# A fused decoder layer: evictions of turned weights put ahead of norm sums, rows, router and gates at the end of the attention train

**Profiler page.** How to read it: one execution, slowest core, us unless ns; L and a number is a source line. 1 busy time by engine, 2 the same in 40 slices (tenths; PEclk the granted TensorE clock), 3 DMA queues, 4 the chain that set the end, 5 groups by cost and what they waited for, 6 DMA issues and landing times.

```text
span 316.7 us, 7206 instructions
## 1 busy us (share of the span) xinstructions
PE 280.4 (89%) x2516; PEld 193.1 (61%) x2516; DVE 214.3 (68%) x866; ACT 176.8 (56%) x519; POOL 188.7 (60%) x207
## 2 busy tenths in 40 slices
PE   2985949899999849879999999986989999999997
PEld 0874415864456724457777777876866437944496
DVE  5479999999999475575566566985783476524311
ACT  3269624478555404389989898986572535123300
POOL 3129897996983032379788778898640199128600
PEclk9999788999999978999999999996899999999999
DMA  7920000000000353877466645574200760085001
GB/s 220 288 70 1 1 1 0 4 0 0 1 0 3 81 151 119 242 235 231 143 192 180 198 145 182 170 201 96 63 0 2 205 161 0 7 239 159 0 2 33
DMA packets 28261, 31.88 MB, mean 101 GB/s; under 512 B 5632, under 2 KB 20416, under 8 KB 28224
## 3 DMA queue, kind: packets, MB, share of 16 engines
q1 hardware_dynamic: 27936, 31.34, 33.9%
q10 hardware_dynamic: 288, 0.07, 0.1%
HBM read 20.94 MB, written 10.45 MB: 99 GB/s over the span
## 4 chain that ended last, share of the span: by engine, by line
PE 56%; DVE 27%; ACT 9%; POOL 3%; issue 3%; DMA 1%; DVEq 0%; POOLq 0%
PE ps L1646 8%; PE ps L1595 6%; PE ps L1629 6%; PE ps L1631 6%; PE ps L1543 5%; DVE ps L1085 5%; PE ps L1407 5%; DVE ps L1088 5%; PE ps L1522 5%; DVE ps L1077 4%; ACT region L876 4%; PE ps L1583 4%; DVE region L1094 4%; PE ps L1563 4%; PE ps L1469 2%
## 5 line engine op out<-in xcount | busy, mean ns | idle before, releaser
L876 ACT ACTIVATE region<-region,nmax 128x120 f32<-128x120 f32 x128 | 48.8, 385 | 6.6 <-DVE nmax L1185 6.6
L641 POOL TENSOR_TENSOR region<-region,maskadd 128x480 f32<-128x480 f32 x32 | 42.0, 1333 | 13.6 <-DMA region<-rel_rows 13.6
L1595 PE MATMUL ps<-hvo,region 120*128 120x128 f32 x256 | 34.8, 286 | 5.7 <-DVE region L1208 3.7
L1595 PEld LDWEIGHTS ps<-hvo,region 120*128 120x128 f32 x256 | 31.6, 196 | 8.4 <-DVE region L1208 4.9
L676 POOL TENSOR_TENSOR region<-region,hvo 128x512 f32<-128x512 f32 x22 | 27.4, 1269 | 15.4 <-DMA hvo<-pw_rows 13.1
L1306 DVE TENSOR_TENSOR region<-hk,ps 128x512 f32<-128x512 f32 x28 | 19.2, 685 | 24.8 <-ACT hk L888 24.8
L888 ACT ACTIVATE hk<-ps 128x512 f32<-128x512 f32 x28 | 16.7, 595 | 32.9 <-PE ps L1631 32.8
L656 POOL TENSOR_TENSOR region<-region,rden 128x480 f32<-128x480 f32 x32 | 32.0, 1000 | 2.5
L1085 DVE TENSOR_REDUCE ps<-ps 128x8 f32<-128x96 f32 x128 | 33.1, 259 | 0.0
L1088 DVE TENSOR_TENSOR ps<-region,ps 128x80 f32<-128x80 f32 x128 | 30.7, 240 | 0.4 <-POOL region L564 0.3
L1077 DVE TENSOR_TENSOR ps<-region,ps 128x80 f32<-128x80 f32 x128 | 30.2, 236 | 0.0
(11 more groups left out here) (171 smaller groups left out, 546.9 us busy)
## 6 DMA issues: line engine op xcount, KB each, us to landing
rel_rows<-region SPq DMA_DIRECT2D x32, 302.0 KB, 3.1
region<-rel_rows SPq DMA_DIRECT2D x64, 120.0 KB, 3.0
hvo<-pw_rows SPq DMA_DIRECT2D x8, 256.0 KB, 5.0
region<-in_W SPq DMA_DIRECT2D x2, 512.0 KB, 4.3
hvo<-pw_rows SPq DMA_DIRECT2D x4, 224.0 KB, 4.2
hvo<-pw_rows SPq DMA_DIRECT2D x4, 192.0 KB, 4.1
hvo<-pw_rows SPq DMA_DIRECT2D x4, 160.0 KB, 4.3
xs<-in_x SPq DMA_DIRECT2D x2, 256.0 KB, 3.6
```

The costliest lines, as they stand in the source:

```text
L641: nc.gpsimd.tensor_tensor(rel[:, m % 3, half, :, :].rearrange("p k (j b) -> p k j b", b=2), rel[:, m % 3, half, :, :].rearrange("p k (j b) ...
L876: ins = nc.scalar.activation(pbuf[:, k % 4, b, :], pbuf[:, k % 4, b, :], ACT.Exp, bias=nmax[:, c:c + 1], accum_out=rsum[:, c:c + 1])
L1595: ins = nc.tensor.matmul(ps[:, Y_BANK, bl * C:(bl + 1) * C], pT[:, k % 4, bl, :], hvo[:, g * GB + bl, q, place * C:(place + 1) * C], start ...
```

**Timings so far.**

| | before |
|---|---|
| time, median of 3 runs | 316.87 us |
| time of the profiled execution | 318.48 us |
| its span | 316.7 us |
| TensorE busy | 280.4 us (89%) |
| VectorE, ScalarE, GpSimd busy | 214.3, 176.8, 188.7 us |
| TensorE in 190:200 | 10.00 of 10 us busy, granted clock 1.00 |
| TensorE in 210:215 | 3.12 of 5 us busy, granted clock 1.00 |
| TensorE in 215:220 | 3.30 of 5 us busy, granted clock 0.65 |
| TensorE in 220:225 | 5.00 of 5 us busy, granted clock 0.67 |
| TensorE in 225:240 | 13.08 of 15 us busy, granted clock 1.00 |
| TensorE in 262:317 | 52.34 of 55 us busy, granted clock 1.00 |

**Task.**

```python
x = x + attn(layernorm(x))             # delta rule scan over 128 tokens, 16 heads of 8
x = x + xattn(layernorm(x), ctx, ctx)  # 8 sequences, 128 queries, 120 keys, 16 heads of 64
x = x + ffn(layernorm(x))              # 8 experts, top 2 (softmax of 2), and a shared one
# xattn, cut:
hq, hk, hv = q @ Wq, k @ Wk, v @ Wv
attn = hq hk + positions(hq, head_r) + hk ub + head_r vb
attn = softmax(where(mask, -INF, attn / sqrt(128)))
out = (attn hv) * sigmoid(q @ head_w)
out = out @ Wo + q
return (out - mean) / sqrt(var + 1e-05) * ln_g + ln_b
# ffn, cut:
top_logits, idx = top_k(x @ Wg, 2)
h = silu(x @ W1[e]) * (x @ W2[e]);  y = sum_e w[e] * (h @ W3[e]) + shared
```

**Patch.** HALF is 13 and Z3_AT is 17. On VectorE the second norm's sums (stages 7 to 9 of `post`) move from the end of step 16 into step 17, behind the eviction of its first turned tile and a reciprocal; the second norm's shift stands behind one more sum and maximum; `logits` and the router's stages 0 to 6 move from the end of steps 18 and 19 to behind the first eviction of steps 19 and 20. On ScalarE the eviction comes ahead of the norm's rows, and each early gate moves a step later, behind the next eviction. On TensorE the turn of the rows z3 moves from the end of step 17 to step 18, behind the scores. GpSimd's root of the second norm keeps its place.

```diff
@@ -343,10 +343,12 @@
         STEPS = NP + VALUES
         HALF = PAIRS - 1 + VALUES
 
-        POST_AT = {HALF + 1: (0, 1, 2), HALF + 2: (4, 6), HALF + 3: (7, 8, 9)}
+        POST_AT = {HALF + 1: (0, 1, 2), HALF + 2: (4, 6)}
+        POST_BEHIND_TURN = {HALF + 4: (7, 8, 9)}
         NORM_AT_STEP = {HALF + 2: 0, HALF + 4: 1}
         Z3_AT = HALF + 4
-        ROUTE_STAGES_AT = {Z3_AT + 1: (0, 1), Z3_AT + 2: (2, 3, 4, 5, 6), Z3_AT + 3: (7, 8, 9, 10, 11, 12)}
+        ROUTE_BEHIND_TURN = {Z3_AT + 2: (0, 1), Z3_AT + 3: (2, 3, 4, 5, 6)}
+        ROUTE_STAGES_AT = {Z3_AT + 3: (7, 8, 9, 10, 11, 12)}
         GATES_AT = SCORES
         EARLY_QUERIES = SCORES + 2
         EARLY_UPS = {STEPS - 3: (0,), STEPS - 2: (1,), STEPS - 1: (2,)}
@@ -665,7 +667,7 @@
                         mask_positions(HALVES * (s - (SCORES - 1)) + half)
                 if SCORES <= s < NP + SCORES:
                     weigh(2 * (s - SCORES))
-                for stage in POST_AT.get(s, ()):
+                for stage in POST_AT.get(s, ()) + POST_BEHIND_TURN.get(s + 1, ()):
                     if stage in (2, 9):
                         inverse_roots(2 + stage // 9, 0)
 
@@ -912,12 +914,14 @@
                     full_out(HALVES * (s - 1) + 1)
                 if EARLY_QUERIES <= s + 1 < NP:
                     hq_out(s + 1)
+                if s >= NP:
+                    turned_out(2 * (s - VALUES) + 1)
                 if s in NORM_AT_STEP:
                     norm_out(0, NORM_AT_STEP[s], z3_ready if NORM_AT_STEP[s] else y_normed)
-                if s >= NP:
-                    turned_out(2 * (s - VALUES) + 1)
                 if s == Z3_AT + 1:
                     z3_out(0)
+                for i in EARLY_UPS.get(s - 1, ()):
+                    gate_act(0, i)
                 if s < NP:
                     full_out(HALVES * s)
                 if s == GATES_AT:
@@ -928,9 +932,9 @@
                     exponentials(2 * (s - SCORES) + 1)
                 if s == Z3_AT + 2:
                     route_exponentials(0)
-                for i in EARLY_UPS.get(s, ()):
-                    gate_act(0, i)
-
+
+            for i in EARLY_UPS[STEPS - 1]:
+                gate_act(0, i)
             shares_out(0)
             for i in range(UP_EARLY, UNITS):
                 gate_act(0, i)
@@ -1332,8 +1336,16 @@
                         turned_out(turned)
                     if i == 0 and SCORES < s <= NP + SCORES:
                         denominators(k - 1)
-                    if i == 0 and s in NORM_AT_STEP:
-                        shift(0, NORM_AT_STEP[s])
+                    if i == 0:
+                        for stage in POST_BEHIND_TURN.get(s, ()):
+                            post(0, stage)
+                    if i == 0 and s == Z3_AT + 2:
+                        logits(0)
+                    if i == 0:
+                        for stage in ROUTE_BEHIND_TURN.get(s, ()):
+                            route(0, stage)
+                    if i == NORM_AT_STEP.get(s):
+                        shift(0, i)
                     if SCORES <= s < NP + SCORES:
                         with_positions(k)
                         maximum(k)
@@ -1347,8 +1359,6 @@
                     attended(0)
                 for stage in POST_AT.get(s, ()):
                     post(0, stage)
-                if s == Z3_AT + 1:
-                    logits(0)
                 for i in EARLY_UPS.get(s - 1, ()):
                     hidden(0, i)
                 for stage in ROUTE_STAGES_AT.get(s, ()):
@@ -1678,6 +1688,9 @@
                     turn(2 * (s - VALUES) + 1)
                 if SCORES <= s < NP + SCORES:
                     scores(s - SCORES)
+                if s == Z3_AT + 1:
+                    pe.wait_ge(hq_ev, NP - EARLY_QUERIES)
+                    turn_z3(0)
                 if s < NP:
                     positions(HALVES * s)
                 if s < SCORES:
@@ -1697,9 +1710,6 @@
                     positions(HALVES * s + 1)
                 if s == Z3_AT + 1:
                     route(0)
-                if s == Z3_AT:
-                    pe.wait_ge(hq_ev, NP - EARLY_QUERIES)
-                    turn_z3(0)
                 if s < STEPS - 1:
                     for i in EARLY_UPS.get(s, ()):
                         if i == 0:
```

**Forecast.** TensorE's waits for evictions bound the train's end: 1.88 + 1.70 = 3.6 us go, perhaps part of 1.8 us more, less a new wait of about 2 us; stepping through gave 3.3 us, the forecast 316.9 - 3.5 = 313.4 us (311.3 to 316.0).

**Effect.** Run time went down by 0.66%.

| | before | changed |
|---|---|---|
| time, median of 8 runs | 317.01 us (315.95 to 318.22) | 314.5 us (313.66 to 316.89) |
| ratio | | 0.9934, 95% interval [0.9907, 0.9961] |
| time of the profiled execution | 318.48 us | 316.19 us |
| its span | 316.7 us | 314.4 us |
| step 17's first turn to the shares' turn behind the train | 32.65 us | 30.73 us |

The kernel is faster by 0.7%, 2.1 us by the ratio and 2.5 us by the medians. The last line of the table is TensorE's time from 210.91 to 243.56 before, and from 210.53 to 241.26 after, 1.92 us less. The other 0.4 us of the spans' difference of 2.3 us is there before the change acts. From the shares' turn to the start of the last down projections it is 58.17 us in both traces (243.56 to 301.73, and 241.26 to 299.43), so what the train gained reached the end whole.

What follows compares the result with a forecast made beforehand.

Steps and rivals of the forecast that it cites:

- its own stepping through: Attention train, followed step by step: second up projection from 231.35 to near 228, train end about 3.3 us earlier than 243.5.
- Both waits of step 17, 1.88 and 1.70 us, were to go: TensorE's waits for VectorE's and ScalarE's evictions before its two values groups: both go, 3.6 us, not all kept.
- A new wait of about 2 us was to come in the next step: Step after the two waits: TensorE waits about 2 us for ScalarE's eviction behind the exponentials, estimated from the work's order.
- its way to the other side: Later norm delays exponentials, GpSimd's root a weighing, later gates up projections: gain lost and 1.5 us more, 318.4 us; slower: 0.07.
- The first up projection was to begin near 228, not at 231.35: Late in the attention train: the up projection that began at 231.35 begins near 228.
- from then on the order is shorter: After the new wait: router work no longer delays evictions, first gate behind one; train ends about 3.3 us before 243.5.
- The gain should reach the end.: After the train: TensorE nearly gapless (52.3 busy of 55 us from 262), second group's norm moved along; 316.9 - 3.5 = 313.4 us.

**Why the prediction was right, and where it was not.**

**The outcome.** The forecast was 313.4 us (311.3 to 316.0), faster by 3.5 us; measured were 314.5 us and 2.5 us (0.9934 of before, 0.9907 to 0.9961). It took 3.5 us from the time where its own stepping through gave 3.3 us; the 0.2 us between them have no term. "The train" is the run of attention steps; its length below is TensorE's time from step 17's first turn of weights to the turn of the router's shares behind step 21.

**The main cause** is that ScalarE now evicts its turned tile before it stands for the second norm's shift. That swap alone, in the kernel before, gave 314.67 us where before had 317.46 (0.9911), and cut the stretch from step 17's first turn to the end of the train from 32.65 to 29.71 us, as much as the whole change by time (314.5, intervals overlap) and more in the traces (30.73). Before, ScalarE idled 2.12 us for the shift and spent 1.65 us on the rows with the tile lying ready, and TensorE waited 1.70 us; in the slow-clock stretch behind that the next turns took 1.92 us instead of 1.07.

**Both waits of step 17, 1.88 and 1.70 us, were to go.** They went. But they were not worth the same. Once ScalarE's eviction is first, moving VectorE's ahead of the norm sums (and the turn of z3 a step later) shortens the train by only 0.31 us more (29.71 against 29.40), since the sums, root and shift come later: the rows began 5.55 us after step 17's first turn, against 4.68 with the ScalarE swap alone (214.88 - 210.20), and the next exponentials stand behind them.

**A new wait of about 2 us was to come in the next step, for ScalarE's eviction behind the exponentials.** The size was near, 1.85 + 0.68 us, and the cause was another. The 1.85 us were for a weighing on GpSimd that stood behind the norm's root, the 0.68 us for VectorE's eviction, behind a reciprocal that had waited 1.98 us for the exponentials. So the exponentials were in it, by another tile than ScalarE's, and that the size came out near is in part luck. The prediction had the held-up weighing only in its way to the other side. Yet with the root put behind that weighing the kernel won nothing: it took 316.27 us, 0.6 us more than the changed kernel beside it. That run also made the rows 1.46 us later (7.01 against 5.55 us after the first turn), so it does not isolate the weighing. In the changed kernel's trace the chain that ended last runs through the norm's sums, shift and rows to the exponentials, and not through the weighing: the wait showed on GpSimd, and the norm's chain set the step.

**The first up projection was to begin near 228, not at 231.35.** It began at 227.07, and 3.9 us had then been won since step 17's first turn, more than the 3.35 us or so of the forecast.

**The step that failed: "from then on the order is shorter", a train ending 3.3 us sooner.** It ended 2.3 us sooner, 1.92 us of it from step 17 on. The last two steps gave back 1.98 us. The router's stages no longer delayed the evictions, but they now delayed step 19's first sum, and with it the exponentials, which began 5.60 us after step 19's first turn (4.17 before, 4.04 with router and gates left in their old places). VectorE's eviction in step 20 stood behind a reciprocal, and that behind these exponentials, so TensorE waited 1.35 us where it had waited 1.11. Behind this wait the granted clock fell (0.80 from 230 to 235, 0.86 from 235 to 240), and the second up projection took 2.98 us instead of 1.72. With that projection run inside the wait the clock stayed at 1.00, the train was 2.45 us shorter, and the kernel took 313.22 us (0.9879, 1.7 us under the change by the ratios, with intervals that touch). With router and gates left in their old places the train was 1.33 us shorter than with them moved, at the same time within the noise (314.36 us). The prediction had no price for a clock drop in a new place, though it had seen one in the old place.

On such drops the Trainium skill, "TensorE: Matmul & The Clock Gate", Part 1: The HAM clock gate, says that the granted clock has two levels, 1.2 and 2.4 GHz, and follows how busy the array was of late. The traces agree as to the levels: ten microseconds at 0.50 in the run with the root moved, 1.00 in the run with the projection inside the wait, and slices between, as 0.80, that can be read as a mix of the two. As to how busy TensorE was they agree in part. With the root moved it was busy 2.23 of the 5 us ahead of the 0.50, but in the changed kernel 2.56 of 5 us in step 18 were followed by 1.00, and 3.67 of 5 us in step 20 already had 0.80.

**"The gain should reach the end."** It did: 58.17 us from the shares' turn to the start of the last down projections, before and after.

**What stays open.** Why waits of 1.85 and 0.68 us in step 18 left the clock at 1.00, and one of 1.35 us in step 20 did not, no run isolates. That router and gates cost time beside the new step 17 rests on the traces, as the intervals of the timings overlap. Whether the drop in step 20 comes in every execution is open too: it is in both profiles of the changed kernel, and both were slower than the median.

**What to carry to other kernels.**

In an in-order engine look for a short piece with its input ready that stands behind one that waits, and swap these two first; here one swap on ScalarE took as much off as the whole change, within the noise. When two waits follow each other in one step, ask what each delayed instruction costs in its new place: ahead of a chain that feeds the next exponentials, removing 1.88 us was worth 0.3 in the train. Work moved from ahead of an eviction to behind it can land ahead of something longer: the router's stages freed an eviction and made the next exponentials 1.4 us later. A remaining wait on TensorE may cost the work behind it as well, so put independent matmuls into it: 1.35 us filled gave 2.45 in the train and 1.7 in time.

**What the runs showed of the hardware.**

A tiny VectorE instruction can take as long as the GpSimd instruction beside it. The shift on 128x4 elements took 0.15 us in the changed kernel, beside a GpSimd instruction of 0.20 us, and 1.23 us with the root moved, from 215.51 to 216.74, while the first of GpSimd's two masking instructions, some 1.3 us each, ran from 215.42. In the kernel before the norm's 128x4 variance took 0.89 us from 213.37, while GpSimd weighed from 213.26 to 214.24; with the root moved it took 0.61 us from 213.74, while a weighing ran to 214.32; in the changed kernel, with GpSimd idle, it took 0.17 us. The Trainium skill, "SBUF — State Buffer", "SBUF: two separate sides", says that VectorE and GpSimd share one port pair which one instruction holds to its end; the other waits, among others a VectorE instruction with two SBUF inputs beside a GpSimd instruction that reads SBUF. The shift is such a one, and the trace agrees with it. The variance has one input, and no run isolates what held it. The long shift delayed the rows, the scores and the exponentials, and no count of busy time shows it as a wait.
